# Expert places found inside the block loop, with a region per expert, and TensorE's product wait moved inside a tile

**Profile.** One profiled execution on the slowest core, in us unless ns is written; L12 is line 12 of the kernel. 1 busy time (PEld: TensorE's weight loads), 2 busy tenths in 40 slices (PEclk: granted clock), 3 DMA queues, 4 the chain that ended last, 5 costly groups with the idle time before them and its releaser, 6 DMA issues.

```text
span 2159.1 us, 38749 instructions
## 1 busy us (share of the span) xinstructions
PE 1642.6 (76%) x5309; PEld 973.3 (45%) x5309; DVE 1492.6 (69%) x3299; ACT 1201.1 (56%) x3458; POOL 1383.8 (64%) x1447
## 2 busy tenths in 40 slices
PE   5567646676666666766667899999999998998267
PEld 2233323233332333333323455555555556997167
DVE  7456536565565665656556899999999995777456
ACT  5657646665656656556565655555555554554034
POOL 3477757777777777777777577777777772010356
PEclk6689888888888898888898999999999999999579
DMA  6655596555555555555555576777776774115143
GB/s 203 211 157 150 158 215 174 158 150 153 155 154 156 149 156 155 152 156 152 153 153 153 156 204 199 203 203 200 202 200 203 205 196 77 35 48 91 41 132 87
DMA packets 294860, 337.41 MB, mean 156 GB/s; under 512 B 112888, under 2 KB 249228, under 8 KB 294187
## 3 DMA queue, kind: packets, MB, share of 16 engines
q0 software_dynamic: 66288, 176.71, 27.5%
q1 hardware_dynamic: 220322, 147.59, 25.9%
q10 hardware_dynamic: 8214, 12.72, 2.3%
HBM read 257.06 MB, written 84.04 MB: 158 GB/s over the span
## 4 chain that ended last, share of the span: by engine, by line
PE 36%; issue 22%; POOL 21%; DMA 11%; DVE 4%; ACT 3%; SPq 2%; POOLq 1%; DVEq 0%; ACTq 0%
PE ps L1261 17%; POOL X L493 11%; PE ps L1262 8%; POOL rows_by_src L502 8%; PE ps L1291 5%; DMA rows_by_src<-X,slot_to 4%; DMA X<-to_table 3%; DMA X<-h_rows,X 2%; PE ps L1284 1%; PE ps L1353 1%; PE ps L1364 1%; POOL rows_by_expert L552 1%; PE ps L1372 1%; DMA X<-rows_by_src 1%; ACT X L575 1%
## 5 line engine op out<-in xcount | busy, mean ns | idle before, releaser
L1261 PE MATMUL ps<-X,PROH 128*128 128x512 f32 x1760 | 1016.3, 661 | 409.6 <-DVE PROH L956 407.8
L493 POOL DMA_INDIRECT X<-h_rows,X x880 | 845.9, 961 | 350.9 <-issue 218.5
L971 DVE TENSOR_TENSOR arena<-arena,ps 128x769 f32 x880 | 835.2, 949 | 19.9 <-PE ps L1262 18.1
L613 ACT ACTIVATE PROH<-dist,ones_m 128x128 f32<-128x128 f32 x880 | 353.4, 402 | 548.2 <-PE ps L1262 514.4
L956 DVE TENSOR_TENSOR PROH<-X 128x256 f32<-128x256 f32 x880 | 378.1, 430 | 395.0 <-DMA X<-h_rows,X 273.5
L1261 PEld LDWEIGHTS ps<-X,PROH 128*128 128x128 f32 x1760 | 343.8, 208 | 551.6 <-DVE PROH L956 507.0
L1262 PEld LDWEIGHTS ps<-PROH 128*128 128x128 f32 x1760 | 360.4, 205 | 474.8 <-issue 474.8
L1262 PE MATMUL ps<-PROH 128*128 128x257 f32 x1760 | 562.2, 403 | 0.0
L502 POOL DMA_INDIRECT rows_by_src<-X,slot_to x416 | 421.4, 1013 | 131.2 <-issue 124.8
L610 ACT ACTIVATE dist<-iota_f,key_blk 128x128 f32<-128x128 f32 x440 | 176.7, 401 | 14.3
L610 ACT ACTIVATE dist<-iota_f,X 128x128 f32<-128x128 f32 x440 | 170.7, 388 | 2.2 <-DMA X<-rows_by_src 2.2
(11 more groups left out here) (218 smaller groups left out, 948.4 us busy)
## 6 DMA issues: line engine op xcount, KB each, us to landing
X<-rows_by_src SPq DMA_DIRECT2D x440, 129.0 KB
X<-in_edge_attr_dram SPq DMA_DIRECT2D x440, 128.0 KB
X<-h_rows,X POOLq DMA_INDIRECT x880
rows_by_expert<-rows ACTq DMA_DIRECT2D x1, 7252.0 KB, 57.1
arena<-rows_by_expert SPq DMA_DIRECT2D x14, 518.0 KB, 3.9
X<-to_table SPq DMA_DIRECT2D x440, 3.0 KB
rows_by_src<-X,slot_to POOLq DMA_INDIRECT x416, 2.6
rows_by_src<-w_gnn SPq DMA_DIRECT2D x1, 3225.0 KB, 25.1
```

Of the source, the lines that this page charges most:

```text
L493: g.indirect_dma_start(out=Xv[:, u, at_:at_ + D], out_offset=None, in_=table_rows[:, :], in_offset=bass.IndirectOffsetOnAxis(ap=Xi[:, u, 2 ...
L613: a.activation(OHv[:, u % RING, :], dist[:, (u % 2) * P:(u % 2 + 1) * P], ACT.Relu, scale=-1.0, bias=ones_m[:, 0:1]).then_inc(oh_ready, 1)
L971: v.tensor_tensor(sums, sums, ps[u % RING][:, 0:SW], ALU.add).then_inc(summed, 1)
L1261: nc.tensor.matmul(acc[:, 0:512], OHv[:, u % RING, :], Xv[:, u, 0:2 * D], start=True, stop=True)
```

**Starting point.**

| what | before |
|---|---|
| time, median of 3 (lowest, highest) | 2155.22 us (2154.85, 2159.9) |
| profiled execution: its time, its span | 2160.92 us, 2159.1 us |
| TensorE busy, VectorE, ScalarE, GpSimd | 1642.6, 1492.6, 1201.1, 1383.8 us |
| padding transfer rows_by_expert<-rows | 7252 KB, 57.1 us to landing |
| second direction, 1240 to 1760 us | TensorE 518.62 us busy of 520, clock 1.00 |
| block loop, 1806 to 1936 us | TensorE 129.38, VectorE 85.21 us busy of 130 |
| VectorE reads the last block's products (L1025) | at 1991.04 us |
| 25 scatters to the order by expert (L552) | from 2027.88 us, the last landed 5.84 us after 2059.57 |
| experts, 2070 to 2159 us | TensorE 77.68, GpSimd 55.25 us busy of 89 |

**Computes.**

```python
def gnn(H, E, ht, W_fwd, b_fwd, W_back, b_back, gamma, beta):
    # per edge and direction: concat(H[idx], E, H[idx] + E, H[idx] * E) @ W.T + b
    agg = segment_sum(messages, msg_dst, n) / maximum(count, 1)
    x = leaky_relu(agg, 0.01) + H
    return (x - mean(x)) * rsqrt(var(x) + 1e-5) * gamma + beta

def ffn(xf, router_w, router_b, W1, b1, W2, b2):            # D=256, hidden 64, 32 experts
    idx = argmax(xf @ router_w.T + router_b)
    h = relu(xf @ W1[idx] + b1[idx])
    return relu(h @ W2[idx] + b2[idx])

x = x + gnn(layernorm(x), edge_attr, stack([src, dst], 1), ...)
x = x + ffn(layernorm(x), ...)
```

**Patch.** The places are found block by block. In turn i VectorE makes a one-hot row `chosen` of the expert picked for block i-6, TensorE multiplies it with the triangle `before` and adds the counts of the earlier blocks, and in the next turn VectorE takes the place from the result. The pipeline becomes one turn deeper. Each expert has a region of fixed size in `rows_by_expert`, so that a place needs no total of all blocks, and GpSimd scatters block b once the loads of block b+8 have been used. The padding transfer goes away; after the loop SyncE and ScalarE write 128 padding rows behind each expert's last row, and 128 spare ones. SyncE then loads each tile of rows by its own transfer, at a row number that VectorE and TensorE compute. In the tile loop TensorE waits for the gathered rows before the first matmul and for the product only before the second. TensorE runs 16 matmuls instead of 6 before the experts.

```diff
 # tile loop, TensorE
-                        pe.wait_ge(prod_ready, n + 1)
                         pe.wait_ge(oh_ready, n + 1)
                         pe.wait_ge(summed, n + 1)
+                        pe.wait_ge(got[u], 16 * k + 16)
+                        if d == TO:
+                            pe.wait_ge(edges_in[u], 16 * k + 16)
                         nc.tensor.matmul(acc[:, 0:512], OHv[:, u % RING, :], Xv[:, u, 0:2 * D], start=True, stop=True)
+                        pe.wait_ge(prod_ready, n + 1)
                         nc.tensor.matmul(acc[:, 512:SW], OHv[:, u % RING, :], PRv[:, u % RING, :], start=True,
                                          stop=True).then_inc(mm_done, 1)
 # tile loop, ScalarE
-            a.dma_start(xs_dram.rearrange("(p g) w -> p g w", p=P),
-                        pad_row.rearrange("p (g w) -> p g w", g=1).broadcast_to([P, FT, XR])
-                        ).then_inc(xs_init, 16)
 # block loop, VectorE, turn(i): first in the turn
+                if has(i, 7):
+                    v.wait_ge(place_ready, b1_)
+                    v.scalar_tensor_tensor(spoiled, place_ps, 1.0, chosen, ALU.mult, ALU.mult,
+                                           accum_out=slot_x).then_inc(place_sum, 1)
+                    v.tensor_tensor(chosen_sum, chosen_sum, chosen, ALU.add).then_inc(sum_ready, 1)
+                    v.wait_ge(place_sum, b1_)
+                    v.tensor_copy(col(slot_xi, b), slot_x).then_inc(place_known, 1)
                 if has(i, 6):
...
-                    v.tensor_copy(col(eid, b), mi8[:, 0:1]).then_inc(picked, 1)
+                    v.tensor_copy(eid, mi8[:, 0:1]).then_inc(picked, 1)
+                    v.wait_ge(picked, b1_ + 1)
+                        v.tensor_scalar(chosen, iota_f[:, 0:NX], eid, None, ALU.is_equal).then_inc(chosen_ready, 1)
                 if has(i, 1):
                     b = i - 1
                     v.wait_ge(agg_ready, b + 1)
 # block loop, TensorE, turn(i)
                 if has(i, 1):
                     pe.wait_ge(agg_read, i)
                     products(0, i - 1)
+                if has(i, 6):
+                    pe.wait_ge(chosen_ready, i - 5)
+                    nc.tensor.matmul(place_ps, before[:, :], chosen, start=True, stop=False)
+                    nc.tensor.matmul(place_ps, ones_m[:, :], chosen_sum, start=False, stop=True).then_inc(place_ready, 1)
                 if has(i, 0):
                     pe.wait_ge(staged, i + 1)
                     transposes(0, i)
                 if has(i, 1):
                     products(1, i - 1).then_inc(agg_ready, 1)
 # block loop, GpSimd: iteration i adds beta to block i's rows, then
+                if i >= 8:
+                    b = i - 8
+                    g.wait_ge(block_done, b + 1)
+                    g.iota(node_id[:, b, :], pattern=[[1, 1]], base=b * P, channel_multiplier=1).then_inc(ids_ready, 1)
+                    g.wait_ge(place_known, b + 1)
+                    g.indirect_dma_start(out=xs_dram[:, :], ...)
 # after the loop, SyncE for experts 0 to 15 and ScalarE for 16 to 31
+        def pad_ends(eng, kind, e0):
+            for e in range(e0, e0 + NX // 2, 8):
+                _, ends = nc.values_load_multi_w_load_instructions(ends_x[0:1, e:e + 8], ...)
+                for row in ends:
+                    eng.dma_start(xs_dram[bass.ds(row, P), :].rearrange("(p a) w -> p (a w)", a=4),
+                                  pad_rows).then_inc(pads_out, 16)
 # rows of a group of 4 tiles, SyncE
-                sp.dma_start(xt2[k % XB], xs_dram[k * ES * P:(k + 1) * ES * P, :]...)
+                for s in range(ES):
+                    sp.dma_start(xt2[k % XB][:, s, :], xs_dram[bass.ds(row[s], P), :]).then_inc(xt_in[k % XB], 16)
 # before the experts, TensorE
-            for i in range(6):
+            for i in range(16):
                 nc.tensor.matmul(f_o_ps[i % 3], ident[:, :], w_gnn[:, 0:D], start=True, stop=True)
```

More of the change, by code:

```diff
@@ L39 @@
 XR = D + 3
+REG = (N // P + 2) * P
+SPARE = NX * REG
 XB = 4
@@ L72, in gnn_ffn @@
         from_dram = dram("rows_by_src", (SLOTS, SENT))
-        xs_dram = dram("rows_by_expert", (FT * P, XR))
+        xs_dram = dram("rows_by_expert", (SPARE + P, XR))
         arena = sb("arena", NBLK * SB)
@@ L183, in gnn_ffn @@
         mi8 = rows[:, 448:456].bitcast(mybir.dt.uint32)
-        eid = rows[:, 460:460 + NBLK]
+        eid = rows[:, 460:461]
+        tile_no = rows[:, 461:462]
+        cols = rows[0:FT, 462:465]
+        cols_i = rows[0:FT, 465:467].bitcast(I32)
+        step_r = rows[:, 96:96 + NX]
         valid = rows[:, 490:491]
-        slot_x = rows[:, 500:500 + NBLK]
-        slot_xi = rows[:, 530:530 + NBLK].bitcast(I32)
+        slot_x = rows[:, 492:493]
+        slot_xi = rows[:, 532:532 + NBLK].bitcast(I32)
         ex = [rows[:, 560 + NX * i:560 + NX * (i + 1)] for i in range(8)]
[L189 to L195, removed]
+        ends_x = rows[0:1, 500:500 + NX].bitcast(I32)
+        tile_row = rows[0:1, 820:820 + FT].bitcast(I32)
+        tile_ei = rows[0:1, 940:940 + 2 * FT].bitcast(I32)
+        chosen, chosen_sum, spoiled = ex[6], ex[7], ex[5]
+        at_least, moved = w_gnn[0:FT, 0:NX], w_gnn[0:FT, NX:2 * NX]
+        pad_rows = w_gnn[0:P // 4, 2 * 6 * D - 4 * XR:]
         xt2 = [arena[:, i * ES * XR:(i + 1) * ES * XR].rearrange("p (s w) -> p s w", s=ES) for i in range(XB)]
@@ L204, in gnn_ffn @@
         b1T = rows[0:NH, 360:360 + NX]
-        pad_row = rows[:, 0:XR]
-        node_id = S0[:, :, XR - 1].bitcast(I32)
+        node_id = S0[:, :, XR - 1:XR].bitcast(I32)
         ps = [ctx.enter_context(nc.psum_tensor(f"ps{i}", [P, 1024], F32)) for i in range(4)]
@@ L222, in gnn_ffn @@
         init_out = sem("init_out")
-        xs_init = sem("xs_init")
         cmp_done = sem("cmp_done")
@@ L259, in gnn_ffn @@
         ffw_in = sem("ffw_in")
-        onehot_ready, ranks_ready = sem("onehot_ready"), sem("ranks_ready")
-        slots_x_ready, xs_out = sem("slots_x_ready"), sem("xs_out")
+        chosen_ready, place_ready = sem("chosen_ready"), sem("place_ready")
+        place_sum, place_known, xs_out = sem("place_sum"), sem("place_known"), sem("xs_out")
+        sum_ready = sem("sum_ready")
+        ends_known, pads_out = sem("ends_known"), sem("pads_out")
         xt_in = [sem(f"xt_in{i}") for i in range(XB)]
@@ L269, in gnn_ffn @@
         out_done = [sem(f"out_done{s}") for s in range(YG)]
+        place_ps = ps[3][:, 512 + 2 * NX:512 + 3 * NX]
+        sum_ps = ps[0][:, 0:NX]
+        col_ps = [ps[1][0:1, i * 64:i * 64 + FT] for i in range(3)]
         f_xT_ps = [banks[i][:, 0:2 * P] for i in range(3)]
@@ L280, in gnn_ffn @@
         blk_ps = [banks[1][:, 0:TILES], banks[3][:, 0:TILES]]
-        DEPTH = 6
+        DEPTH = 7
         def has(i, lag):
@@ L289, in gnn_ffn @@
         block = ctx.enter_context(nc.Block())
+        def pad_ends(eng, kind, e0):
+            for e in range(e0, e0 + NX // 2, 8):
+                _, ends = nc.values_load_multi_w_load_instructions(
+                    ends_x[0:1, e:e + 8], engines=[kind], min_val=0, max_val=SPARE - P,
+                    skip_runtime_bounds_check_because="a region's base and a count of at most N")
+                for row in ends:
+                    eng.dma_start(xs_dram[bass.ds(row, P), :].rearrange("(p a) w -> p (a w)", a=4),
+                                  pad_rows).then_inc(pads_out, 16)
         @block.sync
@@ L375, in _ @@
             sp.wait_ge(loop_done, 1)
-            sp.wait_ge(xs_init, 16)
             for r, v in ((bf_r, b_fwd), (bb_r, b_back), (ga_r, gamma), (be_r, beta), (rb_r, router_b)):
@@ L412, in _ @@
             rows_of(NBLK)
+            sp.wait_ge(pad_ready, 2)
+            sp.wait_ge(ends_known, 1)
+            pad_ends(sp, mybir.EngineType.SP, 0)
+            sp.dma_start(xs_dram[SPARE:SPARE + P, :].rearrange("(p a) w -> p (a w)", a=4),
+                         pad_rows).then_inc(pads_out, 16)
             sp.wait_ge(xs_out, 16 * NBLK)
+            sp.wait_ge(pads_out, 16 * (NX + 1))
+            sp.wait_ge(tiles_known, 1)
             def load_rows(k):
+                _, row = nc.values_load_multi_w_load_instructions(
+                    tile_row[0:1, k * ES:(k + 1) * ES], engines=[mybir.EngineType.SP], min_val=0, max_val=SPARE,
+                    skip_runtime_bounds_check_because="clamped to the spare rows when computed")
                 if k >= XB:
@@ L418, in load_rows @@
                         sp.wait_ge(out_done[t % YG], 16 * (t // YG + 1))
-                sp.dma_start(xt2[k % XB], xs_dram[k * ES * P:(k + 1) * ES * P, :].rearrange("(s p) d -> p s d", p=P)
-                             ).then_inc(xt_in[k % XB], 16)
+                for s in range(ES):
+                    sp.dma_start(xt2[k % XB][:, s, :], xs_dram[bass.ds(row[s], P), :]).then_inc(xt_in[k % XB], 16)
             for k in range(GROUPS_X):
@@ L462, in _ @@
                 g.memset(arena[:, a0:min(a0 + SW, FROM_AT)], 0.0).then_inc(zeroed, 1)
```

(100 more changed lines are left out.)

**Forecast.** GpSimd paces the tile loop's first direction, TensorE is full in the second, and a TensorE-VectorE wait cycle sets the block loop: 2155 - 17 - 34 + 102 = 2206 us, 8 in 10 between 2160 and 2240.

**Outcome.** The edit cost 3.8% of the run time.

The changed kernel takes 2236.99 us (median of 4, 2235.33 to 2243.47) for 2155.52 us before (median of 4): 1.0378 of the time before, 95% interval 1.036 to 1.0396. The medians lie 81.5 us apart, the two profiled spans (2159.1 and 2236.2 us) 77.1 us.

| stretch | before, us | after, us | difference | forecast |
|---|---|---|---|---|
| start to the first matmul of the block loop | 1806.59 | 1785.69 | -20.9 | -17 |
| from there to VectorE's read of the last block's products | 184.45 | 305.14 | +120.7 | +102 |
| from there to the experts' first matmul | 78.81 | 55.06 | -23.8 | -34 |
| experts to the end | 89.25 | 90.31 | +1.1 | 0 |

A forecast was written before the change was run, and what follows sets the result against it.

The forecast's parts named there:

- the cycle closes: Block loop: TensorE waits for `chosen` mid-turn, VectorE for TensorE's second product; 5.1 us more in 20 turns, 102 us.
- a turn at 12.3 us: Block loop: VectorE's and TensorE's parts in succession make a turn about 12.3 us, where it took 7.21.
- VectorE's part: Block loop turn: 6.05 us from reading the products to the next head, plus a head of about 2.2 us.
- TensorE's term: Block loop turn, while VectorE stands still: place matmuls 0.5 us, transposes 0.7, second product 2.76, semaphores 0.3.
- The gain behind the loop: From VectorE's last products read to the experts' first matmul: 78.8 us becomes about 45, a gain of 34.
- the padding behind each expert's region: After the block loop: 17 padding writes on SyncE, taken as 13 us.
- drain and region ends: After the block loop: longer pipeline drain of about 21 us, plus 2 us for the sum and region ends.
- landing and first loads: Before the experts: landing of the padding writes and the first loads of rows, 9 us.
- Without the padding transfer: Tile loop, first direction: GpSimd gets 46 transfers into 60 us instead of 33, so about 17 us come back.
- TensorE's wait for the product: Tile loop: moving it is worth about nothing, as GpSimd paces the first direction and TensorE is full in the second.
- A faster kernel, 2134 us: Alternative: VectorE stalls only some 2 us a turn and the stage after the loop shrinks to 35 us; faster by over 0.3%: 0.14.

**Why the prediction was right on the side and low on the size.**

The main cause is a cycle of waits inside each turn of the block loop. TensorE waits between its two products for `chosen`, which VectorE makes at the head of the same turn, and VectorE, right behind that, waits for the second product. The two engines, which had worked side by side in 7.21 us a turn, now take turns in 13.70 us, and the stretch of the block loop grows from 184.45 to 305.14 us. This is shown from both ends. With the two matmuls that find the places, and their wait, moved to the end of TensorE's turn, behind the router's logits, and every operation kept, a turn took 7.84 us and the kernel 2126.19 us, 0.9834 of the time before. And the kernel before, given only a wait for VectorE's pick between the two products and no work for the places, had a turn of 13.65 us and took 2276.89 us in its one run, for 2162.46. The kernel with the change took 2236.99 us where 2206 had been forecast, near the upper end of the range (2160 to 2240): against the forecast the block loop cost 19 us more, the stage behind it gave back 10 us less, and the tile loop gave back 4 us more.

- The forecast said that the cycle closes and that 20 turns carry it. Between 1822 and 2080 us VectorE waited for the product 20 times, 110.1 us in all, TensorE for `chosen` 19 times, 77.7 us. That held.
- It priced a turn at 12.3 us by adding VectorE's part (8.25 us) and TensorE's (4.26 us, with durations from a busy TensorE). These terms add up to 12.5 us, so 106 us and not 102 for 20 turns. VectorE's part measured 7.9 us (2037.26 to 2045.16), TensorE's 5.75 (2031.51 to 2037.26).
- The failed step is TensorE's term: the forecast kept the durations of full speed. After standing still 4.22 us TensorE took 0.86 us for the place matmuls, 1.32 for the transposes and 3.23 for the product, and VectorE read it 0.34 us later; the kernel with the place matmuls at the end of the turn had 0.65 for the transposes and 2.59 for the product at a granted clock of 1.00, and the forecast 0.5 for the place matmuls. The turn's clock is 0.88, a mean of the levels of 2.4 and 1.2 GHz. The Trainium skill, "TensorE: Matmul & The Clock Gate", section "What's actually happening", has a gate that halves the clock after TensorE was idle; the doubled transposes agree with it (1.32 for 0.65 us).
- Twenty times the 6.49 us by which a turn grew (13.70 for 7.21) would be 130 us; the stretch grew by 120.7 because the first two turns with the cycle and the last took 10.42, 12.90 and 12.56 us, and two of the kernel before 10.23 and 8.58. So the cycle cost 120.7 us where 102 had been forecast.
- The gain behind the loop was forecast as 34 us and came to 23.8. The term that was too small is the padding behind each expert's region: 13 us had been taken for SyncE's 17 writes, a figure that no row stood behind, and it took 20.5 us (2116.23 to 2136.76), 3.2 of them for loading the writes' row numbers (0.71 and 2.46). The terms beside it nearly held: drain and region ends took 25.4 us for 23 (2090.83 to 2116.23), landing and first loads 9.1 for 9 (2136.76 to 2145.89). While the 33 writes of 129.5 KB ran, the DMA engines were 0.90 busy at 188 GB/s, and SyncE's first two writes took 0.35 and 0.33 us to issue, its last five 1.13 to 1.16. So the bytes, and not the issuing alone, seem to set this time; no run wrote fewer, so this is not shown.
- Without the padding transfer 17 us were forecast to come back in the tile loop; the block loop started 20.9 us earlier. With the padding transfer alone put back it started 17.0 us later again, and GpSimd was back at 33 transfers in 60 us instead of 48. The transfer sits on ScalarE's queue and the gathers on GpSimd's, yet one slowed the other; the Trainium skill, "DMA: Bandwidth & Descriptors", section "Issuing engines are not separate DMA queues", says that they share the same 16 engines, and the DMA share of 1.02 in that stretch agrees.
- TensorE's wait for the product, moved behind its first matmul in the tile loop, was forecast at about nothing. Alone it was worth 0.9983 of the time (0.9972 to 0.9993), some 3.7 us. The block loop started 1.4 us earlier there; beside this and the 17.0 us, 2.5 of the 20.9 us are left. Traces of kernels with the same tile loop start the block loop 1.9 and 2.0 us apart (1806.59 and 1808.50, 1785.69 and 1783.67), so these small parts stay unassigned.
- A faster kernel, 2134 us, had been named for the case that VectorE's wait is only some 2 us a turn. The wait was 5.5 us (110.1 / 20), so that case did not come.

**What to carry to other kernels.**

Before work is put into a software pipeline, follow its inputs and outputs once around the turn: if engine A, in the middle of turn i, waits for what B makes in turn i, and B then waits for what A does later in turn i, the turn becomes the sum of both parts, however small the work is. Place the consumer at the end of the turn; here that alone turned 1.0378 into 0.9834 of the time before. Placing it one turn later would open the cycle as well, but was not tried. When TensorE is made to wait in each turn, what follows the wait is to be priced at a lowered clock (here 1.32 us for 0.65, 3.23 for 2.59), and a burst of writes also by the time for which it fills the DMA engines (here 20.5 us for 33 writes).

**What was not expected of the hardware.**

TensorE's loss to the clock depended on more than the length of its idle time. In the changed kernel it stood still 4.22 us a turn and had a granted clock of 0.88; in the kernel before with only a wait for VectorE's pick put between the two products it stood still 3.52 us by the same view and had 0.75, with a second product of 4.72 us (1994.86 to 1999.58) instead of 2.59 at full speed. In the changed kernel the product took 4.12 us in an early turn (1840.73 to 1844.85) and 3.18 in a late one (2074.75 to 2077.93), while the turn stayed between 13.7 and 13.8 us: the place matmuls and transposes ahead of it took 1.31 us in the early turn (from 1839.42) and 2.18 in the late one (from 2072.57), so the slow stretch moved forward within the turn and its cost stayed. Why the two kernels are granted different clocks was not tried.
